# A two-layer image kernel: eight pipeline steps in a register-counted loop, and all steps written out with constant waits and addresses

**Trace summary.** One profiled execution on the slowest core, in us unless ns is written; L12 is line 12 of the kernel. 1 busy time (PEld: TensorE's weight loads), 2 busy tenths in 40 slices (PEclk: granted clock), 3 DMA queues, 4 the chain that ended last, 5 costly groups with the idle time before them and its releaser, 6 DMA issues. The chain is left out here.

```text
span 3769.5 us, 82608 instructions
## 1 busy us (share of the span) xinstructions
PE 3083.1 (82%) x17928; PEld 1696.9 (45%) x17928; DVE 3089.4 (82%) x11127; ACT 2896.0 (77%) x7558; POOL 2548.5 (68%) x3993
## 2 busy tenths in 40 slices
PE   5888888888888888888888888888888888888755
PEld 2444444444444444444444444444444444444432
DVE  6888888888888888888898888888888888888631
ACT  0445888877788778878788787888888787888877
POOL 2555777766777667677777776776777667777653
PEclk9999999999999999999999999999999999999855
DMA  2111111111111111111111111111111111111000
GB/s 81 45 44 39 50 57 56 60 54 49 54 58 55 58 50 54 59 48 60 54 54 59 49 64 49 54 55 54 55 58 54 50 59 52 56 56 52 23 29 34
DMA packets 64738, 197.82 MB, mean 52 GB/s; under 512 B 11391, under 2 KB 14632, under 8 KB 64168
## 3 DMA queue, kind: packets, MB, share of 16 engines
q1 hardware_dynamic: 53928, 172.76, 13.9%
q0 software_dynamic: 10240, 18.89, 1.9%
HBM read 134.60 MB, written 57.02 MB: 51 GB/s over the span
## 5 line engine op out<-in xcount | busy, mean ns | idle before, releaser
L422 PE MATMUL banks<-wcT,xc 128*128 128x512 f32 x2304 | 1258.9, 650 | 141.3 <-DVE mx L772 99.6
L556 ACT ACTIVATE ffn_hid<-banks 128x384 f16<-128x384 f32 x2304 | 1026.1, 486 | 312.1 <-PE banks L399 287.8
L772 DVE TENSOR_REDUCE mx<-banks 128x1 f32<-128x512 f32 x1152 | 770.7, 683 | 241.7 <-PE banks L422 233.1
L399 PE MATMUL banks<-ffn_xT,w1q 128*128 128x384 bf16 x2304 | 683.6, 350 | 183.0 <-ACT ffn_hid L556 137.4
L1044 POOL TENSOR_TENSOR ffn_f<-ffn_y,b2q 128x864 f16<-128x864 f16 x256 | 469.2, 1833 | 417.4 <-DVE nb L757 317.7
L422 PEld LDWEIGHTS banks<-wcT,xc 128*128 128x128 f32 x2304 | 429.9, 205 | 387.7 <-issue 190.6
L399 PEld LDWEIGHTS banks<-ffn_xT,w1q 128*128 128x128 bf16 x2304 | 230.0, 100 | 800.8 <-ACT ffn_hid L556 588.5
L863 DVE TENSOR_SCALAR ffn_hid<-ffn_hid,b1q 128x1152 f16<-128x1152 f16 x768 | 412.2, 548 | 126.3 <-ACT ffn_hid L556 126.2
L1047 POOL TENSOR_TENSOR x<-x,ffn_f 128x864 f32<-128x864 f32 (+1 forms) x256 | 470.1, 1836 | 66.3 <-POOL ffn_f L1044 66.1
L590 ACT ACTIVATE ffn_x<-x,cols 128x96 fp8e5<-128x96 f32 x1152 | 461.4, 456 | 0.0
L556 ACT ACTIVATE ffn_y<-banks 128x480 f16<-128x480 f32 (+1 forms) x512 | 257.0, 530 | 226.8 <-PE banks L407 225.4
(11 more groups left out here) (147 smaller groups left out, 4445.1 us busy)
## 6 DMA issues: line engine op xcount, KB each, us to landing
xt<-x_tok_in SPq DMA_DIRECT2D x128, 432.0 KB, 3.2
xc<-x_chan_in SPq DMA_DIRECT2D x128, 432.0 KB, 3.6
out_tok<-x SPq DMA_DIRECT2D x128, 432.0 KB, 2.5
win<-x_tok_in,xrow POOLq DMA_INDIRECT x128, 2.5
wrow<-vector_table,vidx POOLq DMA_INDIRECT x128, 2.7
shift<-shift_in SPq DMA_DIRECT2D x1, 960.0 KB, 5.3
vector_table<-wtab SPq DMA_DIRECT2D x1, 384.0 KB, 2.9
w1raw<-w_in SPq DMA_DIRECT2D x1, 288.0 KB, 5.8
```

Of the source, the lines that this page charges most:

```text
L399: last = pe.matmul(bank[:, 0:GW], w1q[:, ffn.layer, c * P:(c + 1) * P], ffn.xT[:, g * GW:(g + 1) * GW], start=True, stop=True)
L422: last = pe.matmul(ps_score[score_bank(j)], xc[p][:, j, :], wcT[:, :], start=True, stop=True)
L556: return nc.scalar.activation(dst, src, ACT.Copy)
L772: nc.vector.tensor_reduce(mx[p][:, j:j + 1], ps_score[score_bank(j)], AX.X, ALU.max).then_inc(score_taken, 1)
```

**Starting point.**

| | us |
|---|---|
| median of 3 runs | 3753.29 |
| lowest and highest run | 3747.94, 3765.6 |
| profiled execution, its own time | 3771.28 |
| its span | 3769.5 |

**Reference program.**

```python
# convolution-like mixer, per 3x3 patch (16*32*32 patches, 9 pixels each)
y = einsum('ncij,vc->nvij', patches, w_mask)            # 512 vectors against every pixel
y = y / (x_norm * w_norm)
max_sim, idx = max / argmax over (vector, pixel)        # one vector and one pixel per patch
inp = concat([max_act*max_sim + w_mask[max_ch]*(1-max_sim), sim_map_max])      # 96 + 9 numbers
h   = leaky_relu(inp @ w_i1.T + b_i1, 0.2)
vcs = tanh(h @ w_i2.T + b_i2)
out = (relu(vcs @ w_l1.T + b_l1) @ w_l2.T + b_l2) through w_conv, spread over the 9 pixels
# feed-forward of a layer (there are two), per pixel, rounded to an 8 bit float format at each product
h = relu(qlinear(x, W1, b1)); y = qlinear(h, W2, b2)    # 96 -> 384 -> 96
# second layer's mixer: local response normalization
y = x / (2 + 1e-4 * box5x5(sum over channels of x*x)) ** 0.75
```

**Patch.** The loop of eight steps and everything that serves it is gone. `steps` calls `body(Step(k))` for k = -4 to 140, all written out on every engine. Each wait compares with a constant, each slice and each DRAM address is a constant, and all `hold` calls and their five semaphores are removed. Order of work, tiles, buffers and arithmetic stay as they are.

```diff
     def wait(self):
-        if not isinstance(self.base, int) or self.base + self.done > 0:
+        if self.base + self.done > 0:
             self.eng.wait_ge(self.sem, self.base + self.done)
@@ def wait_past(eng, sem, value):
-    if not isinstance(value, int) or value > 0:
+    if value > 0:
         eng.wait_ge(sem, value)
-def hold(eng, passed):
-
-    eng.sem_inc(passed, 1)
-        passed = {e: sem(f"waits_passed_by_{e}") for e in ("sync", "tensor", "scalar", "vector", "pool")}
@@ class Step
-            def __init__(self, n, slot, like=None):
-                k = n * SLOTS + slot
-                known = n * SLOTS + slot if isinstance(k, int) else like
-                tile = lambda part: k + PARTS[part] if 0 <= known + PARTS[part] < NT else None
+            def __init__(self, k):
+                known, n = k, k // SLOTS
+                tile = lambda part: k + PARTS[part] if 0 <= k + PARTS[part] < NT else None
@@ 
-        def steps(eng, body):
-            for slot in range(-PARTS["fs"], 0):
-                body(Step(0, slot))
-            for n in range(min(2, NI)):
-                for slot in range(SLOTS):
-                    body(Step(n, slot))
-            if NI > 3:
-                with eng.Fori(2, NI - 1) as n:
-                    for slot in range(SLOTS):
-                        body(Step(n, slot, 2 * SLOTS + slot))
-            if NI > 2:
-                for slot in range(SLOTS):
-                    body(Step(NI - 1, slot))
-            for k in range(NT, NT - PARTS["rtail"]):
-                body(Step(*divmod(k, SLOTS)))
-        def at(buf, index):
-            if isinstance(index, int):
-                return buf[:, index]
-            s = buf[:, bass.ds(index, 1)]
-            return s.rearrange("p s j c -> p (s j) c") if len(buf.shape) == 4 else s.rearrange("p s j -> p (s j)")
+        def steps(body):
+            for k in range(-PARTS["fs"], NT - PARTS["rtail"]):
+                body(Step(k))
@@ SP
                 wait_past(sp, x1_ready, t - XT + 1)
-                hold(sp, passed["sync"])
                 wait_past(sp, stats_ready, t - 1)
-                hold(sp, passed["sync"])
-                sp.dma_start(at(xt, t & XT - 1), x_tok[t] if isinstance(t, int) else
-                             x_tok[bass.ds(t, 1)].rearrange("k p j c -> (k p) j c")).then_inc(xt_loaded[p], 16)
+                sp.dma_start(xt[:, t & XT - 1], x_tok[t]).then_inc(xt_loaded[p], 16)
...
-            steps(sp, body)
+            steps(body)
@@ PE, fill
                         if u == 0:
                             pe.wait_ge(ffn.x8_ready, tile + 1)
-                        hold(pe, passed["tensor"])
                         for i in range(J // G):
@@ ACT, norm
-                hold(act, passed["scalar"])
                 for j in range(j0, j1):
@@ DVE, win_vector
                 dve.wait_ge(win_scored, f2 + 1)
-                hold(dve, passed["vector"])
                 f2c.begin(f2)
                 f2c.add(nc.vector.max(vtop[:, :], ps_score[0]))
                 next(between, None)
                 f2c.wait()
-                hold(dve, passed["vector"])
                 nc.vector.max_index(vidx[:, :], vtop[:, :], ps_score[0]).then_inc(vidx_ready, 1)
...
```

More of the change, by code:

```diff
@@ L353, in body @@
                     sp.wait_ge(x4_ready, k.rtail + 1)
-                    hold(sp, passed["sync"])
-                    sp.dma_start(out[k.rtail] if isinstance(k.rtail, int) else
-                                 out[bass.ds(k.rtail, 1)].rearrange("k p j c -> (k p) j c"),
-                                 x4[k.q][:]).then_inc(x4_stored[k.q], 16)
-            steps(sp, body)
+                    sp.dma_start(out[k.rtail], x4[k.q][:]).then_inc(x4_stored[k.q], 16)
+            steps(body)
             for stored in x4_stored:
@@ L548, in body @@
                 window_sums(k, 10, WINDOW_PARTS)
-            steps(pe, body)
+            steps(body)
         @block.scalar
@@ L601, in lrn_pixels @@
                     wait_past(act, x4_ready, k.pre - XT + 1)
-                    hold(act, passed["scalar"])
                 for j in range(j0, j1):
-                    last = nc.scalar.activation(x3[:, k.pre3, j, :], at(x2, k.pre & RING - 1)[:, j, :],
+                    last = nc.scalar.activation(x3[:, k.pre3, j, :], x2[:, k.pre & RING - 1][:, j, :],
                                                 ACT.Identity, bias=cols[k.q][:, 1, j:j + 1],
@@ L672, in body @@
                 norm1(k, 5, J)
-            steps(act, body)
+            steps(body)
         @block.vector
@@ L793, in select @@
                 wait_past(dve, win_loaded, f1 * 16)
-                hold(dve, passed["vector"])
-                nc.vector.tensor_tensor(xrow[:, :], jidx[:, 0:1], row_base[:, f1:f1 + 1] if isinstance(f1, int) else
-                                        row_base[:, bass.ds(f1, 1)], ALU.add).then_inc(xrow_ready, 1)
+                nc.vector.tensor_tensor(xrow[:, :], jidx[:, 0:1], row_base[:, f1:f1 + 1],
+                                        ALU.add).then_inc(xrow_ready, 1)
                 f1c.add(nc.vector.tensor_copy(jf[:, :], jidx[:, 0:1]))
@@ L952, in body @@
                     dve.wait_ge(xt_loaded[k.p], landed(k.fs, k.p))
-                    last = group_stats(1, at(xt, k.fs & XT - 1), between)
+                    last = group_stats(1, xt[:, k.fs & XT - 1], between)
                 if k.f2 is not None:
@@ L959, in body @@
                     dve.wait_ge(x2_ready, k.tail + 1)
-                    last = group_stats(2, at(x2, k.tail & RING - 1), between)
+                    last = group_stats(2, x2[:, k.tail & RING - 1], between)
                 if k.rear is not None:
@@ L977, in body @@
                 run(between)
-            steps(dve, body)
+            steps(body)
         @block.gpsimd
@@ L1006, in moments @@
                 mc.link(tt(var3[:, :, :], ss3[:, :, :], inv_c[:, :, :], ALU.mult))
-                hold(pool, passed["pool"])
                 mc.add(nc.gpsimd.tensor_copy(args[:, 3, :], ss3[:, 1, :]))
@@ L1031, in dot_product @@
                 pool.wait_ge(wrow_loaded, (f2 + 1) * 16)
[L1032 removed]
                 unit = wrow[:, C:2 * C].rearrange("p (o c) -> p o c", o=1).broadcast_to([P, J, C])
[L1034 removed]
+                tt(prod_dot[:, :, :], xt[:, f2 & XT - 1], unit, ALU.mult).then_inc(dot_chain, 1)
                 pool.wait_ge(dot_chain, f2 + 1)
@@ L1053, in tile_columns @@
                 wait_past(pool, ffn1.x8_ready, k.columns - 1)
-                hold(pool, passed["pool"])
                 for i in range(4):
-                    last = nc.gpsimd.tensor_copy(cols[k.p][:, i, :], at(cols_i[i], k.columns & SLOTS - 1))
+                    last = nc.gpsimd.tensor_copy(cols[k.p][:, i, :], cols_i[i][:, k.columns & SLOTS - 1, :])
                 last.then_inc(cols_ready, 1)
@@ L1151, in _ @@
             pool.wait_ge(table_stored, 16)
-            steps(pool, body)
+            steps(body)
     return nc
```

21 lines of the change are left out of this document (8 added, 13 removed).

**Predicted.** Three engines, PE, DVE and ACT, were taken as nearly full, handing work on in fixed order. Savings of 81.1 + 16.9 + 4.3 + 0.5, less 18.4, plus 12, gave 96.4 us off 3753.3: 3657 us, range 3600 to 3705.

**After the run.** Run time went down by 3.2%.

The changed kernel is faster: 3637.88 us median of ten runs (3634.55 to 3650.78) against 3764.45 us for the kernel before (ten runs, 3742.39 to 3773.42). The ratio is 0.9683 with a 95% interval of 0.9662 to 0.9703, so 3.2% less time. Forecast were 3657 us and a range of 3600 to 3705; the time lies inside it.

What follows compares the result with a forecast made beforehand.

Steps and rivals of the forecast that it cites:

- part 3: Clock falls: those in slots 3 to 6 stay, no gain; slots 7 and 0 get them too, 18.4 us given back.
- part 2: Register work in loop steps goes: 16.9 us in slots 3 to 6, 4.3 us in slots 1 and 2.
- part 4: Removing the 24 hold calls in all steps: 12 us, from DVE's waits between `max` and `max_index`.
- The comparison of written-out with loop steps: Written-out steps in the old trace forecast the loop's: 211.7 us an image without falls, against 222.7 in the loop.
- Part 1: The loop's return, in slots 7 and 0: removing 12 returns saves 6.76 us each, 81.1 us.
- Part 5: Instruction supply for the longer written-out program on each engine: no charge.
- The first: Rival: the clock falls go with the returns, giving 3599 us; chance 0.10.
- The second: Rival: the holds matter more, on PE's side before its transposes, giving 3618 us; chance 0.14.
- the third: Rival: the pause belongs to the image's start, not the loop, so it stays, giving 3720 us; chance 0.04.
- The fourth: Rival: clock falls become the normal state, in every step but slot 2, giving 3780 us; chance 0.06.
- about two for each image: Sign for part 3: stretches of clock 0.94 still there in slots 3 to 0, about two for each image.

Runs made afterwards that it cites:

- the run with the hint: The kernel before with one prefetch-hint instruction per engine at the top of each loop iteration; returns, registers and holds kept: 3725.93 us, ratio 0.9898.
- The runs that were to test theory A: The kernel after with two (3639.98 us) or four (3640.04 us) one-column memsets more per step on DVE, or one copy more on ACT (3640.7 us).
- the fillers: Two matmuls with unused results per step where PE waits for DVE: in the kernel after 3622.14 us, ratio 0.9623; in the kernel before 3723.5 us, 0.9889.

**Why the prediction was right in its direction and short in its size.**

The measured time lies 19 us below the forecast, but that is closer than the working deserves. I took the saving off the median of three runs, 3753.3 us, and ten runs gave 3764.45; off that the same saving would have been 3668 us. The size to judge is the saving: 96 us forecast, 127 measured (131.0 in the profiled executions). Of the 34.6 us between 96.4 and 131.0, part 3 was short by 33.8 and slots 1 and 2 of part 2 by 12.3, while the 12 us of part 4 did not come.

**The comparison of written-out with loop steps.** Right as a method: an image that is written out in the kernel after takes (2764.4 / 13) 212.6 us with its falls, against 211.7 in the forecast without them. What went wrong lies in how much of the 11 us per image I let stay.

**Part 1, the return.** Right in its sum, 75.7 us in slots 7 and 0 against 81.1 before the charge for falls, and right on the cause: the run with the hint shows it. But 6.8 us a return were not all pause. The pause is 3.0 to 3.1; the rest were falls and register work in the two steps around it. The run with the hint took 36.8 us of pauses away and gave 39 us in all, 3.3 for each of 12; the one with two images for each return took 17.8 us away and gave 35, with six falls fewer in slots 3 to 6.

**Part 2, register work.** Slots 3 to 6 without falls were right (102.5 before, 101.3 after, 101.2 forecast). Mis-sized were slots 1 and 2, 4.3 us forecast and 16.6 measured. I had compared 13 images with one written-out step of each slot, the two of 27.3 and 32.6 us. In the kernel after slot 1 takes 27.0 and slot 2 between 31.2 and 32.0. One step was too small a sample, and both stood one image behind the loop; in the median slot 1 went from 27.7 to 27.0 and slot 2 from 32.1 to 31.7.

**Part 3, the falls that stay.** This is the step that failed. I kept all falls of slots 3 to 6 as a cost that the change doesn't touch (39.9 us) and charged 18.4 us more. In the kernel after slots 3 to 6 fell from 24 falls to 9, worth 20.8 us beyond the forecast, and slots 7 and 0 gave 13.0 us more than forecast. What the runs show in its place: a first fall comes about as easily in a written-out step (9 in slots 3 to 6 after, 10 such starts before), but it is seldom followed by another. In the five kernels that keep register work in their steps, 45 of 66 falls in slots 3 to 6 were followed by one in the next step; in six written-out ones (without fillers) 8 of 52. It isn't the holds (written out with holds: 3 of 9) and not the pause (hinted loop: 8 of 15, with the series from 1230.9 us). So what is left is the register work in the steps, alone or together with the holds. Why it does this is open. The runs that were to test theory A, the length of the step, left that length as it was, but the kept traces say something on it. Here is a step with a fall and the one behind it: k = 28 in the kernel before, k = 28 in the kernel after, and k = 83 written out with holds:

```profile
817.90:845.00 27.10, 23.71 (x137) 12.79 (x136) 22.90 (x84) 22.57 (x60) 19.66 (x29) 0.94 0.17 56
845.00:872.30 27.30, 23.82 (x138) 12.90 (x138) 22.97 (x86) 22.66 (x60) 19.29 (x29) 0.94 0.18 56
...
807.10:834.20 27.10, 23.77 (x138) 12.84 (x138) 23.03 (x88) 22.58 (x60) 20.04 (x30) 0.94 0.17 56
834.20:859.50 25.30, 21.97 (x137) 12.09 (x136) 22.92 (x84) 22.46 (x60) 19.29 (x29) 1.00 0.19 60
...
2273.50:2300.70 27.20, 23.52 (x137) 12.79 (x136) 22.75 (x84) 22.44 (x60) 20.61 (x33) 0.94 0.18 55
2300.70:2327.70 27.00, 23.63 (x137) 12.80 (x137) 22.82 (x86) 22.55 (x60) 19.71 (x29) 0.94 0.18 56
```

In slots 3 to 6 of all these kernels, 17 of 20 falling steps of 27.05 to 27.20 us were followed by a fall where there is register work, and none of 20 written-out ones; of 22 written-out ones still shorter 4 were. So at the same length the two forms differ, and the length of the step alone isn't the cause. Between 27.2 and 27.5 us it was 20 of 25 and 3 of 3, which leaves room for it as a part. That falls of ordinary steps as such hang on PE's short wait is shown by the fillers, in the kernel after and in the loop (24 falls in slots 3 to 6 to 4).

Longer waits of PE have falls too. The wait of 3 us in slot 2, filled, lost its fall in each image, and each of the 12 pauses at the returns had a fall of its own, and all 12 went with them. The falls of ordinary steps did not hang on these: they stayed when the 3 us pauses of the loop had gone, and went when a wait of 0.5 us was filled. The row of k = 14 pointed that way, and it was right not to expect them all gone with the returns.

**Part 4, the holds.** 12 us forecast, nothing measured (0.9682 with them, 0.9683 without). The row behind it was read rightly: DVE's gap between `max` and `max_index` did close: from the start of one to that of the other it is 0.84 us written out with holds, 0.73 without. A hold there is one record of DVE's sequencer that waits and increments, 21 ns (median, line 106); in the kernel after the wait stands in the record of the instruction behind it. But the step did not get shorter with it: 25.29 us with the gap, 25.36 without. DVE stands idle for some 2.4 us of an ordinary step, so a gap that closes on it need not shorten the step. I had taken what DVE saves for what the step saves.

**Part 5, supply of instructions.** Right. The two queues moved 4.04 MB against 6.17, and no pause of PE or DVE over 0.3 us without a releaser appeared in the straight code.

**The rivals.** The first (falls go with the returns) was wrong in its cause and right in a good part of its effect: the 12 falls at the returns did go with them, and 15 of the 24 in slots 3 to 6 went too, though by the writing out and not by the returns; I had given it 0.10. The second (the holds on PE's side) got nothing, and the third fell with the hint, which leaves the image's start as it is. The fourth, series without end, is the opposite of what the written-out steps do. The marks that I set for part 3, "about two for each image" in slots 3 to 0, were off too: the measured number was one.

**What to carry to other kernels.**

Where a trace has the same work in both forms, compare stretches of equal work and split them by cause (pause, clock, register work) before deciding what stays; take each form over many steps, since one step may be off by half a microsecond. Busy time saved on an engine isn't time saved in the step. To see whether an engine sets the period, put a small instruction on it, make sure in the trace that its busy time did grow, and see whether the step grows. When PE waits for half a microsecond in every step and the clock falls, a filler matmul in that wait can be worth its place (here 16 us, and 42 in the loop), and a loop whose return shows a pause without a releaser should get the hint for its branch back (39 us here) or be written out (127 us, with registers and holds gone too).

**What the hardware showed that I had not expected.**

Two matmuls in each step whose results nobody reads took 16 us off 3638. Twelve more in slot 2 brought the clock of that slot from 0.89 to 1.00. Register operations of 32 to 57 ns on the sequencers went together with series of clock falls, 45 of 66 against 8 of 52, and so at the same length of the falling step. And one hint instruction for each engine and iteration took PE's branch back from 3.6 to 0.36 us (medians of the records) and with that the pause on each return of the loop, the return itself still taken, and with the pause its fall of the clock. The loop without its holds wasn't tried, so the holds' effect is known for written-out steps alone, and series that need holds and register work together aren't ruled out.
